# Attention block with a gated recurrence on one core: loads, closing transposes, last sums and the place of x2 are changed together

**Profile.** One profiled execution on the slowest core, in us unless ns is written; L12 is line 12 of the kernel. 1 busy time (PEld: TensorE's weight loads), 2 busy tenths in 40 slices (PEclk: granted clock), 3 DMA queues, 4 the chain that ended last, 5 costly groups with the idle time before them and its releaser, 6 DMA issues.

```text
span 2040.3 us, 38820 instructions
## 1 busy us (share of the span) xinstructions
PE 1945.1 (95%) x10784; PEld 730.4 (36%) x10784; DVE 1639.7 (80%) x3638; ACT 1252.0 (61%) x2542; POOL 348.1 (17%) x449
## 2 busy tenths in 40 slices
PE   6999899999999999999999999999999999999993
PEld 4666323333332333233323323332333333355552
DVE  6888889999898999799978979997999998244335
ACT  3444157777776777677767767776777777521122
POOL 4666520011100010000001101100000001111012
PEclk9999789999999999899989989998999999999996
DMA  4999842222222222222222222222222210010002
GB/s 169 333 334 339 303 116 63 63 63 73 76 76 67 74 76 63 64 63 63 64 63 63 71 63 72 77 75 63 71 77 63 63 67 15 17 31 11 19 0 83
DMA packets 115880, 184.06 MB, mean 90 GB/s; under 512 B 17248, under 2 KB 85344, under 8 KB 115424
## 3 DMA queue, kind: packets, MB, share of 16 engines
q1 hardware_dynamic: 114960, 179.55, 28.3%
q10 hardware_dynamic: 720, 2.11, 0.3%
HBM read 115.18 MB, written 61.68 MB: 87 GB/s over the span
## 4 chain that ended last, share of the span: by engine, by line
PE 90%; DVE 4%; issue 3%; ACT 2%; DMA 1%; POOL 0%; DVEq 0%; ACTq 0%; SPq 0%; POOLq 0%
PE ps L937 24%; PE ps L916 21%; PE ps L959 18%; PE ps L954 4%; PE ps L1063 4%; PE ps L1072 4%; PE ps L851 4%; PE ps L995 3%; DVE mx_c L1256 2%; PE ps L863 2%; PE ps L846 2%; PE ps L866 1%; PE ps L971 1%; ACT probs L756 1%; PE ps L964 1%
## 5 line engine op out<-in xcount | busy, mean ns | idle before, releaser
L756 ACT ACTIVATE probs<-ps 128x512 f32<-128x512 f32 (+4 forms) x2176 | 1040.7, 571 | 399.5 <-PE ps L916 399.0
L1256 DVE TENSOR_REDUCE mx_c<-ps 128x1 f32<-128x512 f32 x1536 | 957.5, 681 | 103.1 <-PE ps L959 99.8
L959 PE MATMUL ps<-kc_sb,cq_sb 96*128 96x512 bf16 x1536 | 543.2, 391 | 2.9 <-ACT neg L767 2.3
L916 PE MATMUL ps<-cq_sb,kc_sb 98*128 98x512 bf16 (+1 forms) x1664 | 541.0, 379 | 1.0 <-issue 0.6
L937 PE MATMUL ps<-probs,v_sb 128*17 128x512 f32 (+4 forms) x4352 | 539.7, 568 | 1.3 <-issue 0.2
L959 PEld LDWEIGHTS ps<-kc_sb,cq_sb 96*128 96x128 bf16 x1536 | 123.8, 97 | 464.8 <-issue 217.7
L1245 DVE CUSTOM_DVE_ANT_0 ps<-ps,mask_qk 128x128 f32<-128x128 f32 (+3 forms) x512 | 235.8, 520 | 61.4 <-PE ps L954 57.3
L613 POOL TENSOR_SCALAR_AFFINE_SELECT probs<-probs 128x512 f32<-128x512 f32 x128 | 81.6, 637 | 857.8 <-ACT probs L756 857.8
L916 PEld LDWEIGHTS ps<-cq_sb,kc_sb 98*128 98x128 bf16 (+1 forms) x1664 | 162.0, 99 | 183.5 <-ACT probs L756 48.9
L954 PE MATMUL ps<-k_sb,q_sb 96*128 96x128 bf16 (+3 forms) x512 | 135.6, 321 | 13.7 <-DVE mx_s L1245 12.0
L916 PE MATMUL ps<-q_sb,k_sb 98*128 98x256 bf16 (+3 forms) x512 | 126.1, 315 | 14.8 <-issue 14.8
(11 more groups left out here) (97 smaller groups left out, 1457.3 us busy)
## 6 DMA issues: line engine op xcount, KB each, us to landing
kc_sb<-kc_d SPq DMA_DIRECT2D x192, 200.1 KB, 3.1
kc_d<-kc_st SPq DMA_DIRECT2D x16, 1200.8 KB, 6.8
v_d<-v_st SPq DMA_DIRECT2D x8, 2312.0 KB, 11.0
v_sb<-v_d SPq DMA_DIRECT2D x32, 578.0 KB, 4.3
k_sb<-k_d SPq DMA_DIRECT2D x192, 64.0 KB, 2.7
q_sb<-q_d SPq DMA_DIRECT2D x192, 64.0 KB, 2.5
cq_sb<-cq_d SPq DMA_DIRECT2D x192, 64.0 KB, 2.3
ctx_in<-in_ctx_t SPq DMA_DIRECT2D x8, 800.5 KB, 12.9
```

Source lines behind the costliest of these rows:

```text
L756: nc.scalar.activation(buf[0:keys, h, lo:T], ps[0:keys, h, lo:T], ACT.Exp, scale=float(1.0 / np.sqrt(D))).then_inc(probs_ready, 1)
L916: nc.tensor.matmul(ps[0:keys, h, lo:T], lhs[g][0:ROWS_M, h, j * P:j * P + keys], rhs[g][0:ROWS_M, h, lo:T], start=True, stop=True).then_in ...
L959: mm = nc.tensor.matmul(bank[:, :], cq_sb[ng][0:ROWS, h, qt * P:(qt + 1) * P], kc_sb[ng][0:ROWS, h, c * BANK:(c + 1) * BANK], start=True, ...
L1256: nc.vector.tensor_reduce(out=mx_c[:, c, qt * G + h:qt * G + h + 1], in_=bank[:, :], op=ALU.max, axis=AX.X).then_inc(used, 1)
```

**Timings so far.**

- time, median of 3 runs: 2044.15 us (2041.7 to 2044.65)
- profiled execution: time, span: 2042.05 us, 2040.3 us
- busy over the span: PE 95%, DVE 80%, ACT 61%, POOL 17%
- granted TensorE clock, mean: 0.97

**Reference program.**

```
x = x + xattn(layernorm(x), ctx)     # x 8x512x256, ctx 8x1601x128, 16 heads of 16
x = x + ffn(layernorm(x))

xattn(x, c):   y = softmax(causal(q @ k.T / 4)) @ v  +  softmax(qc @ kc.T / 4) @ vc
               return y @ Wp + bp     # q, k, v, qc from x; kc, vc from c

ffn(x):        # the batch index is the step of the recurrence
               for t in 0..7:
                   f, i = sigmoid(x[t] @ wf.T + c @ uf.T + bf), sigmoid(x[t] @ wi.T + c @ ui.T + bi)
                   g = tanh(x[t] @ wc.T + c @ uc.T + bc)
                   c = f * c + i * g
               return tanh(x @ wo.T + c @ uo.T + bo)   # c is the last one, for all t
```

**Change tried.**

- SP loads x and the context of batch 0 and waits for that context before it loads batch 1. ScalarE's queue issues the projection weights only once x of batch 0 is there, and the bias rows and wp behind them, each with a semaphore of its own. TensorE does the first two units of context products ahead of the first transposes, and the rows of ones of buffer 0 are written by POOL instead of VectorE.
- In stage C the transposes stand behind five of the six gates, with their copies at the same place on ScalarE. `gates_x` waits for each bank by itself. `update` is reordered so that the first half of c is joined while the last gate is read.
- x2 of each batch is stored to `out` within the loop and seven of them are loaded back before the end. POOL's copies of x2 are gone, and its `add_bias` waits for the normalised x.
- At the end VectorE adds hx and the product straight from PSUM for all eight batches, and then x2 for all eight, each with a buffer of its own.
- ScalarE's wait for the end of stage A stands behind its first copy of maxima, and the projection and transposes in the last step of B move from tiles 2 and 8 to tiles 4 and 10.

```
--- before.py
+++ after.py
@@ -153,10 +153,8 @@
             ct_half = sb(sd, "ct_half", [P, NC, T])
             yt = sb(sd, "yt", [P, NC, T])
             hx_all = sb(sd, "hx_all", [P, B, NQ, C])
-            x2_all = sb(sd, "x2_all", [P, B, NQ, C])
-            cu = sb(sd, "cu", [P, NQ, C])
-            NF = 4
-            fin = [sb(sd, f"fin{i}", [P, NQ, C]) for i in range(NF)]
+            fin = [sb(sd, f"fin{i}", [P, NQ, C]) for i in range(B)]
+            x2_back = [sb(sd, f"x2_back{i}", [P, NQ, C]) for i in range(B - 1)]
         ACC_BANK, MISC_BANK, MISC_BANKS = 4, 5, 3
...
@@ -248,7 +249,7 @@
         VALUE_AFTER = {j * UNITS // V_UNITS: j for j in range(V_UNITS)}
         STATS_AT, JOIN_AT, FACTORS_AT, XHAT_AT, TRANSPOSE_AT = 3, 4, 5, 8, 11
-        WCTX_DMAS, W_DMAS = 3, 2
+        WCTX_DMAS = 2
         GATES = 3 * NC
...
@@ -412,10 +415,12 @@
                 sp.dma_start(v_d[bass.ds(b * HG, HG)].rearrange("g p n -> p g n"),
                              v_st[half][:, :, :, :, :].rearrange("p g t h d -> p g (t h d)")).then_inc(v_stored[half], 16)
-            for stored in kc_stored + self_stored + v_stored + out_stored:
+            for stored in kc_stored + self_stored + v_stored:
                 sp.sem_inc(stored, 16)
             load_x(0, 0)
             load_ctx(0, 0)
+            sp.wait_ge(ctx_loaded[0], 16)
             load_x(1, 1)
...
@@ -508,18 +513,26 @@
             wait_phase_b(sp)
+            def store_x2(t):
+                sp.wait_ge(statc_done, t + 1)
+                sp.dma_start(out[t].rearrange("(t p) c -> p t c", p=P), x2[:, :, :]).then_inc(x2_stored, 16)
             with sp.Fori(1, B) as t:
                 sp.wait_ge(xb_made, t)
                 sp.dma_start(xc[:, :, :], x[t].rearrange("(t p) c -> p t c", p=P)).then_inc(xc_loaded, 16)
-            with sp.Fori(0, B // NF) as i:
-                for q in range(NF):
-                    sp.wait_ge(o_ready[q % 2], i * (NF // 2) + q // 2 + 1)
-                    sp.dma_start(out[i * NF + q].rearrange("(t p) c -> p t c", p=P),
-                                 fin[q][:, :, :]).then_inc(out_stored[q], 16)
-            for q in range(NF):
-                sp.wait_ge(out_stored[q], 16 * (B // NF) + 16)
+                store_x2(t - 1)
+            store_x2(B - 1)
+            sp.wait_ge(x2_stored, 16 * B)
+            for q in range(B - 1):
+                sp.dma_start(x2_back[q][:, :, :],
+                             out[q].rearrange("(t p) c -> p t c", p=P)).then_inc(x2_returned, 16)
+            for q in range(B):
+                sp.wait_ge(o_ready, q + 1)
+                sp.dma_start(out[q].rearrange("(t p) c -> p t c", p=P), fin[q][:, :, :]).then_inc(out_stored, 16)
+            sp.wait_ge(out_stored, 16 * B)
...
@@ -588,6 +601,10 @@
                                             in1=st[:, 1, :], op=ALU.subtract).then_inc(part3_made, 1)
             factors(0)
+            pool.wait_ge(norm_ready, 1)
+            for n, k in enumerate((kc_sb[0], k_sb[0])):
+                nc.gpsimd.memset(k[ROWS:ROWS_M, :, :], 1.0).then_inc(ones_set[0], 1)
+                pool.wait_ge(ones_set[0], n + 1)
             with pool.Fori(0, B // 2 - 1) as i:
...
@@ -628,10 +645,11 @@
             def add_bias(t):
+                pool.wait_ge(rows_loaded, 16)
                 pool.wait_ge(xc_loaded, t * 16 + 16)
                 if not isinstance(t, int):
-                    pool.wait_ge(statc_done, t)
+                    pool.wait_ge(xh_ready, t)
                 nc.gpsimd.tensor_tensor(out=xb[:, :, :], in0=xc[:, :, :],
                                         in1=rows[:, ROW_P:ROW_P + 1, :].broadcast_to([P, NQ, C]),
...
@@ -639,10 +657,6 @@
             def factors_c(t):
                 pool.wait_ge(mvc_ready, t + 1)
                 norm_factors(t * 3, mvc, lntc, lnc_step, normc_ready)
-            def keep_x2(t):
-                nc.gpsimd.tensor_copy(x2_all[:, t, :, :], x2[:, :, :]).then_inc(x2_kept, 1)
             def batch_b(b, first, last):
...
@@ -665,17 +679,9 @@
             wait_phase_b(pool)
-            keep_x2(0)
             with pool.Fori(1, B) as t:
                 add_bias(t)
                 factors_c(t)
-                keep_x2(t)
-            with pool.Fori(0, B // NF) as i:
-                for q in range(1, NF, 2):
-                    pool.wait_ge(h_ready, i * NF + q + 1)
-                    nc.gpsimd.tensor_tensor(out=fin[q][:, :, :], in0=x2_all[:, i * NF + q, :, :], in1=fin[q][:, :, :],
-                                            op=ALU.add).then_inc(o_ready[1], 1)
...
@@ -683,9 +689,10 @@
             act.sem_inc(gates_read, GATES)
             act.dma_start(wctx[:, :, :], w_ctx).then_inc(wctx_loaded, 16)
             act.dma_start(cols[:, :], b_cols).then_inc(wctx_loaded, 16)
-            act.dma_start(rows[:, :, :], b_rows.partition_broadcast(P)).then_inc(wctx_loaded, 16)
+            act.wait_ge(x_loaded[0], 16)
             act.dma_start(wproj[:, :, :, :], w_proj).then_inc(w_loaded, 16)
-            act.dma_start(wp[:, :, :], w_p).then_inc(w_loaded, 16)
+            act.dma_start(rows[:, :, :], b_rows.partition_broadcast(P)).then_inc(rows_loaded, 16)
+            act.dma_start(wp[:, :, :], w_p).then_inc(wp_loaded, 16)
...
@@ -740,7 +747,6 @@
             batch_a(B // 2 - 1, 1, True)
-            wait_phase_a(act)
             COPY_AFTER = G - 1
...
@@ -789,6 +795,7 @@
                         copy_output(1, s)
             copy_maxima(0, 0, unit_of(-1, 0, SMAX_T))
+            wait_phase_a(act)
             batch_b(0, True, False)
             with act.Fori(1, B - 1) as b:
...
@@ -808,29 +815,28 @@
                     act.wait_ge(cu_ready, first_unit + k + 1)
                     nc.scalar.activation(xt2[:, k, :], ps[:, 6 + k, :], ACT.Copy).then_inc(cu_used[k], 1)
-            def gates(t):
+            def gates(t, between=lambda: None):
                 act.wait_ge(c_ready, t * NC + NC)
-                for m in range(NC):
-                    for k, g in enumerate(ORDER):
-                        act.wait_ge(gates_ready, t * GATES + m * 3 + k + 1)
-                        if g == 2:
-                            bias, scale = cols[:, COL_G + m:COL_G + m + 1], 1.0
-                        else:
-                            bias, scale = half_cols[:, g * NC + m:g * NC + m + 1], 0.5
-                        nc.scalar.activation(gate[g][:, m, :], ps[:, m * 3 + k, :], ACT.Tanh, bias=bias,
-                                             scale=scale).then_inc(gates_read, 1)
+                for n, (m, (k, g)) in enumerate((m, kg) for m in range(NC) for kg in enumerate(ORDER)):
+                    act.wait_ge(gates_ready, t * GATES + n + 1)
+                    if g == 2:
+                        bias, scale = cols[:, COL_G + m:COL_G + m + 1], 1.0
+                    else:
+                        bias, scale = half_cols[:, g * NC + m:g * NC + m + 1], 0.5
+                    nc.scalar.activation(gate[g][:, m, :], ps[:, m * 3 + k, :], ACT.Tanh, bias=bias,
+                                         scale=scale).then_inc(gates_read, 1)
+                    if n + 1 == XT_AFTER:
+                        between()
             with act.Fori(0, B - 1) as t:
                 copy_y(t + 1, t * 6 + 2)
-                gates(t)
-                evac_xt(t + 1, t * 6 + 8)
+                gates(t, lambda: evac_xt(t + 1, t * 6 + 8))
             gates(B - 1)
-            with act.Fori(0, B // NF) as i:
-                for q in range(NF):
-                    act.wait_ge(z_ready, i * NF + q + 1)
-                    nc.scalar.activation(fin[q][:, :, :], fin[q][:, :, :], ACT.Tanh).then_inc(h_ready, 1)
+            for q in range(B):
+                act.wait_ge(z_ready, q + 1)
+                nc.scalar.activation(fin[q][:, :, :], fin[q][:, :, :], ACT.Tanh).then_inc(h_ready, 1)
...
@@ -874,13 +880,17 @@
                         mm = nc.tensor.transpose(ps[:, k, t * P:(t + 1) * P], xin[half][:, t, k * P:(k + 1) * P], ident[:, :])
                     mm.then_inc(t_ready, 1)
-            def batch_a(i, half, last):
+            def batch_a(i, half, last, first=False):
                 b = i * 2 + half
                 pe.wait_ge(ctx_loaded[half], i * 16 + 16)
                 for place, u in enumerate(UNIT_ORDER):
                     if place == FIRST_SELF:
-                        pe.wait_ge(w_loaded, 16 * W_DMAS)
+                        if first:
+                            pe.wait_ge(consts_made, 6)
+                            x_transposed(0, 0)
+                        pe.wait_ge(w_loaded, 16)
                         pe.wait_ge(xt_ready, b * NC + NC)
                     if place == TRANSPOSE_AT and not last:
...
@@ -888,10 +898,10 @@
                     if place in VALUE_AFTER:
                         value_unit(b, half, VALUE_AFTER[place])
-            pe.wait_ge(consts_made, 6)
-            x_transposed(0, 0)
             pe.wait_ge(wctx_loaded, 16 * WCTX_DMAS)
-            with pe.Fori(0, B // 2 - 1) as i:
```

(86 more changed lines are left out.)

**After the run.** Faster: a run takes 1.3% less time than it did.

The changed kernel takes 2017.28 us (median of 4 runs, 2016.17 to 2019.04), the kernel before 2042.93 us beside it (2040.52 to 2044.65). The ratio is 0.9874, with a 95% interval of 0.986 to 0.9888: 1.3% faster, by 25.65 us. The spans of the two profiled executions differ by 24.3 us (2040.3 and 2016.0); the rest lies between executions.

The account below looks back on a forecast made before the run. It took the first loads' shared landing to bound the start, TensorE the recurrence, and POOL-slowed additions, then stores, the end. Terms 7 + 7.3 + 1 + 0.5 + 3.8 + 0.5 = 20.1 us gave 2024 us, range 2018 to 2031.

Parts of the forecast that it names:

- the start: First loads: x and context of batch 0 ahead of the other 3 MB, by about 7 us; 7 us gained.
- the recurrence: Gates' x part: transposes before the sixth gate hide the evacuation of xt behind 1.7 us of matmuls; 7.3 us gained.
- the output: End of the kernel, from the last c product to the end of the span: 2.5 us gained.
- TensorE's clock at the last products: Last products, half speed after a 3.50 us gap: a shorter gap might give back 2.9 us, counted as 0.5.
- c joined 1.3 us sooner: At the end of the recurrence: ct joined 1.3 us sooner, included in the 5.6 us by which sums finish sooner.
- sixteen sums of 1.2 us: Final additions: sixteen VectorE sums, 19.5 us in all, replace pairs slowed by POOL; done 5.6 us sooner, ct's 1.3 included.
- a queue of stores: Last stores: eight of 0.5 MB within 10 us ask more than 335 GB/s, so 3.8 us counted instead of 5.6.
- the copy of the maxima that no longer waits for the last store of stage A: After stage A: the neg copy frees at most 2 us, SP's queue takes most back; 0.5 us gained.
- The later projection in the last attention step: Last attention step: projection placed later; 1 us gained.
- The fear that the recurrence would lose clock once it had no gaps: Recurrence: clock granted 0.9 instead of 1.00, adding 22 us and giving 2046; chance of a slower kernel 0.02.

**Why the prediction was right in direction and too small.**

**The main cause.** The 24.3 us between the two profiled executions are in four places: 6.9 us at the start, 8.9 us in seven turns of the recurrence, 3.9 us between the last gate and the end of the last c products (1.3 from joining c sooner, 2.7 from TensorE's clock), and 3.4 us in the output; small terms are the other 1.2. The largest is the recurrence: with its transposes alone put back behind the last gate the kernel took 2027.78 us, 10.5 more, 8.9 of them in the seven turns. Stage B took 1505.0 us for 1505.1. The prediction summed 20.1 us and gave 2024 us, 2018 at the lowest; measured were 2017.28, 25.65 us under the kernel before. The terms that failed in size are TensorE's clock at the last products (0.5 us predicted, 2.66 measured), the recurrence (7.3, 8.9) and the output (2.5, 3.4). A further 1.2 us is no term of the sum: the prediction started from 2044.15 us, and the kernel before took 2042.93 beside the changed one. The lowest of 2018 allowed for a gain of 26.15 us.

**The clock at the last products was the largest mis-sized term.** The prediction counted 0.5 us as the weighted value of 2.9 that might come back; 2.66 came. A gain that comes nearly whole, in part or not at all belongs in the two ends of the range, not as a fifth of it in the sum. The reasoning, that a shorter gap might keep the clock, is not borne out by the runs. The kernels that were run show this (gap of TensorE before the last sixteen products, and their time):

| kernel | gap, us | last products, us |
|---|---|---|
| before | 3.50 | 6.37 |
| changed | 2.23 | 3.72 |
| c joined late in the last turn | 3.31 | 3.72 |
| closing transposes behind all six gates | 2.23 | 5.41 |
| rows of ones written by VectorE | 2.23 | 5.41 |
| four more that kept the changed end | 2.23 | 3.72 |

With a gap of 2.2 us the products ran at the full 2.4 GHz in five kernels and partly at 1.2 GHz in two others; with 3.31 us they ran at full speed. One of the two that fell had waits in every turn, the other none. So neither the length of the gap, from 2.23 to 3.31 us, nor the place of the transposes fixes the outcome; it changes between executions or with something that no edit here held still. In the two that fell, the granted clock went down only after the products had run for 0.3 to 0.4 us. POOL's copies of x2, which the change also removed, and the gap of 3.50 us of the kernel before were not put back. As far as the runs show, the 2.66 us of the profiled execution are in part luck: the same gap kept them here and lost 1.7 of them in two other kernels. The Trainium skill, TensorE: Matmul & The Clock Gate, Part 1, says that the hardware's view of TensorE's activity runs free and "doesn't reset when your kernel starts"; by that rule the same gap would sometimes cost the clock and sometimes not. The traces fit it; that the phase is the cause was not shown, as no run set it.

**The recurrence: right mechanism, too small a term.** The prediction took 7.3 us from the idle time that the page gives for the wait for xt, the transposed x that the gates' x part needs. The place of the transposes alone was worth 8.9: with them behind the sixth gate again, and all else as changed, a turn took 29.69 us for 28.42. The page's row counts only the time in which TensorE shows nothing. The measure of a wait is the distance from the last product ahead of it to the same point behind it: from the end of the gates' c part to the next x part 1.93 us passed before, of which only the 0.88 us of the transposes remain, and the x part behind the wait took 10.56 for 10.30 us. The first is 1.05 us in each of seven turns, about what the row gave (1.04); the second, 0.26 us, came in six of them and is the part that the row does not hold.

**The start: right size, wrong reason.** The prediction gave 7 us, nearly all to the order of the loads. With the loads alone put back, the end of stage A (the first maxima product behind it) came 2.5 us later, not 7. That end had moved by 6.91 us in all, and it did follow the first product from x one for one, as predicted; only where the rows of ones alone were given back to VectorE did it fall behind by 2 us more, as the first products from x ran at half speed there. In the table, TensorE first does the transposes of x or the context products:

| loads | ones | TensorE first | statistics of x | first product from x | first maxima product |
|---|---|---|---|---|---|
| at once | VectorE | transposes | 11.68 | 23.49 | 226.30 |
| at once | VectorE | context | 9.96 | 18.00 | 220.88 |
| at once | POOL | context | 6.08 | 18.98 | 221.87 |
| batch 0 alone | VectorE | context | 9.96 | 18.59 | 223.47 |
| batch 0 alone | POOL | transposes | 5.72 | 17.70 | 220.51 |
| batch 0 alone | POOL | context | 5.65 | 16.50 | 219.39 |

Each row is one execution. Four more traces with the last row's start had their first maxima product at 217.58 to 219.26, so the whole gain was 6.9 to 8.7 us, and each single difference has as much room. Beyond that, the gains do not add. TensorE's new order without the rest had 5.4 us of the 6.9 (226.30 to 220.88), loads and ones without the order 5.8 (to 220.51). Each shortens the same row of work, transposes and then some 4 us of context products behind a late x: one by doing the context products while x is normalised, the other by having x earlier. One part stays open. In the one trace of the kernel before x landed at 11.66 us, in all others by 6.1, also with the loads at once and the ones by VectorE, so about 1.7 us of the 5.4 (statistics at 11.68 for 9.96) are that landing and not the order. SP issued x at 1.66 us there and at 1.42 in the others; whether those 0.24 us are the reason was not tried.

**The output.** The prediction had three terms here: c joined 1.3 us sooner (measured 1.27), sixteen sums of 1.2 us, and a queue of stores. 18.23 us for the sums against 22.81 for the old pairs gives 4.6 us, the removed copy of the last product out of PSUM another 1.1, and the span now ends 6.25 us after the last sum, for 3.93, which takes 2.3 back: 3.4 in all, for 2.5 predicted, as the sums took 1.14 us each, start to start, and not 1.22. The prediction read the old sums as 2.2 us each; that is the mean of pairs in which one took 1.2 us and the other 3.4, beside POOL's. The removed waiting for POOL is read from these rows; no run put POOL's sums back. That the stores bind the end was predicted and is shown: with half their bytes the kernel took 2013.57 us, 3.7 less, and the span ended 2.5 us after the last sum. From 2003 to 2015 us the eight stores leave at 334 to 345 GB/s with a DMA share of 1.03 or 1.04, so faster sums behind the first store would gain nothing more; a first store that leaves sooner might, which was not tried.

**Small terms.** The stretch with the copy of the maxima that no longer waits for the last store of stage A gave 0.1 us (0.5 predicted); SP still waits for that store ahead of its next transfers, which is the likely reason, but this was not tried alone. The later projection in the last attention step gave 0.8 (1 predicted). The fear that the recurrence would lose clock once it had no gaps did not come true: it was granted 1.00 throughout.

**What to carry to other kernels.**

Price a wait by the distance between the same two points with and without it, from the chain, and not by the idle time ahead of one row; the row held 7.3 of 8.9 us here. When two edits act on one row of work (a load that comes late, and the work queued behind it), price each with and without the other, since either may have most of the gain. A term that may come or not, like TensorE's clock behind a short gap, is two cases with two times, and the range has to reach both. Before a difference of 1 or 2 us between two traces is given to an edit, look at how far the same point moves in traces that the edit does not touch.

**What was not expected of the hardware.**

- With gaps of 2.2 to 3.3 us before them, the same sixteen products took 3.72 us in six kernels and 5.41 in two others; half a clock for part of them is worth 1.7 us of 2017.
- A gap of 2.22 us at the start (ones by VectorE) was followed by transposes at 1.94 for 1.04 us and products at 3.75 for 1.95; it cost the kernel more than the delay that made it.
- With every load asked for at once, x of batch 0, the first of its queue, was there by 6.08 and 5.3 us in two kernels and at 11.66 in the kernel before.
- The granted clock read 1.00 from 8 to 15 us in the changed kernel and in another with the same start, yet the same two context products took 1.54 us in the one and 0.84 in the other.
